# A state-space layer inside a four-layer kernel: dt products between channel tiles, output transposes ahead of the last chunk, a root without a table

### What is the reference?

```python
def mamba2_block(x, W_in, conv_w, conv_b, dt_bias, A_log, D, norm_w, W_out, W_lin, b_lin):
    # x: (1, 2048, 128); D_INNER 256, D_STATE 64, 4 heads of 64, chunks of 128
    zxbcdt = x @ W_in
    z, xBC, dt = jnp.split(zxbcdt, [D_INNER, D_INNER + CONV_DIM], axis=-1)
    xp = jnp.pad(xBC, ((0, 0), (D_CONV - 1, 0), (0, 0)))
    conv = conv_b + sum((xp[:, k:k + L, :] * conv_w[:, k] for k in range(D_CONV)))
    xBC = jax.nn.silu(conv)
    xh, Bmat, Cmat = jnp.split(xBC, [D_INNER, D_INNER + D_STATE], axis=-1)
    dt = jax.nn.softplus(dt + dt_bias)
    A = -jnp.exp(A_log)
    ...
    dA = jnp.einsum('bclh,h->bhcl', dtc, A)
    A_cum = jnp.cumsum(dA, axis=-1)
    ...
    Y = (Y_diag + Y_off + xh * D[:, None]).reshape(Bsz, L, D_INNER)
    Y = Y * jax.nn.silu(z)
    Y = Y * jax.lax.rsqrt(jnp.mean(Y * Y, axis=-1, keepdims=True) + EPS) * norm_w
    out = Y @ W_out
    return out @ W_lin + b_lin
...
# layer 1, attention: only the two score vectors matter here
s1 = jnp.einsum('nhc,hc->nh', (h @ W1.T + b1).reshape(n, HEADS, C), a1)
s2 = jnp.einsum('nhc,hc->nh', (h @ W2.T + b2).reshape(n, HEADS, C), a2)
...
# the whole
x = x + L0_gnn(layernorm(x), adj);  x = x + L0_ffn(layernorm(x))      # L0_ffn is mamba2_block
x = x + L1_gnn(layernorm(x), adj);  x = x + L1_ffn(layernorm(x))
x = x + L2_gnn(layernorm(x), adj);  x = x + L2_ffn(layernorm(x))
x = x + L3_gnn(layernorm(x), adj);  x = x + L3_ffn(layernorm(x))
```

### What does the change do?

In the front part the dt products are issued after the first channel tile of the convolution input instead of before it. VectorE adds the linear bias and three of the first tile's six taps ahead of the dt arithmetic and three behind it, and ScalarE takes the two Exp ahead of the second tile's copies. At the end of the layer the first three output chunks are transposed before the last chunk's result is awaited, and ScalarE copies them ahead of the last chunk's square. The attention vectors of layer 1 are multiplied there too, into the end of bank 7, followed by eight filler products (`keep_busy`). The root of the mean square no longer uses ScalarE's Sqrt: VectorE makes a first guess from the bits of the number and refines it in three Newton rounds.

```diff
@@ -174,6 +174,7 @@
         CONV_ORDER = (2, 0, 1)
         RZ = 3
         WARM = 2
+        EARLY = 3
         HALF_N = N // 2
         TAPS = ((0, 0), (0, 1), (1, 0), (0, 2), (1, 1), (1, 2))
         Z_BESIDE = 5
@@ -187,7 +188,7 @@
         alog_exp = sem("alog_exp")
         rowin_ready = sem("rowin_ready"); row_ps = sem("row_ps"); E_ready = sem("E_ready"); G_ps = sem("G_ps")
         M_ready = sem("M_ready"); xdt_ready = sem("xdt_ready"); y_ps = sem("y_ps"); y_done = sem("y_done")
-        h_ready = sem("h_ready"); s_ps = sem("s_ps"); sq_done = sem("sq_done"); yrms_var = sem("yrms_var"); yrms_sqrt = sem("yrms_sqrt")
+        h_ready = sem("h_ready"); s_ps = sem("s_ps"); sq_done = sem("sq_done")
         yT_ps = sem("yT_ps"); yT_ready = sem("yT_ready"); mo_ps = sem("mo_ps"); mo_read = sem("mo_read")
 
 
@@ -665,6 +666,18 @@
                     gather(1, i, jt)
 
 
+            def attention_vectors(a, q, bank):
+
+                u = ps[:, bank, BLK - 8:BLK]
+                if q == 2:
+                    for k, (w, av) in enumerate((("W1n", "A1"), ("W2n", "A2"))):
+                        mm(u[:, 2 * k:2 * k + 2], W[w][:], W[av][:], start=True, stop=True, skip_group_check=True)
+                        i = mm(u[:, 4 + 2 * k:6 + 2 * k], W["b12"][:, k:k + 1].broadcast_to([P, P]), W[av][:],
+                               start=True, stop=True, skip_group_check=True)
+                else:
+                    i = mm(u[:, 0:2], W["W3WT"][:], W["a3"][:], start=True, stop=True)
+                i.then_inc(a["u_ps"], 1)
+
             def mamba():
                 pe.wait_ge(agg_read, 9)
                 keep_busy(0, 16)
@@ -677,13 +690,12 @@
                 i.then_inc(front_ps, 1)
                 pe.wait_ge(xnT_ready, 2 * NB)
 
-                for c in range(T):
-                    i = mm(ps[:, 5, c * NH:(c + 1) * NH], tok(c), W["win"][:, DIN:DIN + NH],
-                           start=True, stop=True, skip_group_check=True)
-                i.then_inc(front_ps, 1)
-
                 for u, m in enumerate(CONV_ORDER):
                     if u == 1:
+                        for c in range(T):
+                            i = mm(ps[:, 5, c * NH:(c + 1) * NH], tok(c), W["win"][:, DIN:DIN + NH],
+                                   start=True, stop=True, skip_group_check=True)
+                        i.then_inc(front_ps, 1)
                         pe.wait_ge(wol_ready, 1)
                         pe.wait_ge(dt_read, 1)
                     if u == 2:
@@ -765,9 +777,14 @@
                     mm(ps[:, 4 + c % 2, DIN:2 * DIN], CT[:, c * P:(c + 1) * P], Hst[:, c % 2, :],
                        start=True, stop=True, skip_group_check=True).then_inc(y_ps, 1)
 
-                pe.wait_ge(y_done, T)
                 for c in range(T + 2):
                     if c < T:
+                        if c == 2:
+                            pe.wait_ge(y_done, T - 1)
+                        if c == EARLY:
+                            attention_vectors(A1, 2, 7)
+                            keep_busy(6, 8)
+                            pe.wait_ge(y_done, T)
                         if c >= 3:
                             pe.wait_ge(yT_ready, c - 2)
                         for k in range(2):
@@ -790,14 +807,8 @@
                 if q == 6:
                     keep_busy(0, 8)
                 pe.wait_ge(x_ready, q)
-                if q == 2:
-                    for k, (w, av) in enumerate((("W1n", "A1"), ("W2n", "A2"))):
-                        mm(ps[:, 4, 2 * k:2 * k + 2], W[w][:], W[av][:], start=True, stop=True, skip_group_check=True)
-                        i = mm(ps[:, 4, 4 + 2 * k:6 + 2 * k], W["b12"][:, k:k + 1].broadcast_to([P, P]), W[av][:],
-                               start=True, stop=True, skip_group_check=True)
-                else:
-                    i = mm(ps[:, 4, 0:2], W["W3WT"][:], W["a3"][:], start=True, stop=True)
-                i.then_inc(a["u_ps"], 1)
+                if q == 6:
+                    attention_vectors(a, q, 4)
                 keep_busy(5, 14 if q == 2 else 12)
                 norm_transposes(q)
                 pe.wait_ge(xnT_ready, NB * (q + 1))
@@ -1338,11 +1349,11 @@
                         A(conv[m][:, b * BLK:(b + 1) * BLK], ps[:, 4 * (u % 2) + b, :], ACT.Identity,
                           bias=W["convb"][:, m:m + 1], scale=W["convw"][:, m, KC - 1:KC]).then_inc(raw_read, 1)
                 conv_input(0)
-                conv_input(1)
 
                 A(Aneg, W["alog"][:], ACT.Exp).then_inc(alog_exp, 1)
                 act.wait_ge(softplus_arg, 1)
                 A(small[:, 3, :], small[:, 2, :], ACT.Exp).then_inc(softplus_act, 1)
+                conv_input(1)
                 act.wait_ge(softplus_arg, 2)
                 A(small[:, 5, :], small[:, 4, :], ACT.Ln).then_inc(softplus_act, 1)
                 conv_input(2)
@@ -1383,11 +1394,10 @@
                     if c >= 2:
                         square(c - 2)
                 square(T - 2)
-                square(T - 1)
-                A(small[:, 11, T:2 * T], small[:, 11, 0:T], ACT.Copy).then_inc(sq_done, 1)
-                act.wait_ge(yrms_var, 1)
-                A(small[:, 11, 2 * T:3 * T], small[:, 11, T:2 * T], ACT.Sqrt).then_inc(yrms_sqrt, 1)
                 for c in range(T):
+                    if c == EARLY:
+                        square(T - 1)
+                        A(small[:, 11, T:2 * T], small[:, 11, 0:T], ACT.Copy).then_inc(sq_done, 1)
                     act.wait_ge(yT_ps, c + 1)
                     if c >= 3:
                         act.wait_ge(mo_ps, c - 2)
@@ -1757,15 +1767,17 @@
                     return u.rearrange("p (c h) -> p c h", h=NH)
 
 
+                dve.wait_ge(xn_act, XN_ACT[1] + T // 3)
+                dve.wait_ge(xn_ready, XN_DVE[2])
+                din(V.tensor_tensor(x[:, :, :], x[:, :, :], W["blin"][:].unsqueeze(1).broadcast_to([P, T, D]), ALU.add))
+                dve.wait_ge(consts, 4)
+                convolve(0, TAPS[:3])
                 dve.wait_ge(front_ps, 2)
                 V.tensor_tensor(h4(v[0]), h4(ps[:, 5, 0:T * NH]), W["dtb"][:].unsqueeze(1).broadcast_to([P, T, NH]), ALU.add).then_inc(dt_read, 1)
                 dve.wait_ge(dt_read, 1)
                 din(V.tensor_scalar(v[1], v[0], -1.0, None, ALU.mult))
                 V.tensor_tensor(v[2], v[0], v[1], ALU.min).then_inc(softplus_arg, 1)
-                dve.wait_ge(xn_act, XN_ACT[1] + T // 3)
-                din(V.tensor_tensor(x[:, :, :], x[:, :, :], W["blin"][:].unsqueeze(1).broadcast_to([P, T, D]), ALU.add))
-                dve.wait_ge(consts, 4)
-                convolve(0)
+                convolve(0, TAPS[3:])
                 dve.wait_ge(softplus_act, 1)
                 V.tensor_scalar(v[4], v[3], 1.0, None, ALU.add).then_inc(softplus_arg, 1)
                 dve.wait_ge(softplus_arg, 2)
@@ -1829,9 +1841,14 @@
                     V.tensor_tensor(sz[:, c, :], sz[:, c, :], yscr[:, 1, :], ALU.mult).then_inc(y_done, 1)
                 dve.wait_ge(sq_done, 1)
                 k = small[:, 11, :]
-                V.tensor_scalar(k[:, T:2 * T], k[:, T:2 * T], 1.0 / DIN, EPS, ALU.mult, ALU.add).then_inc(yrms_var, 1)
-                dve.wait_ge(yrms_sqrt, 1)
-                newton_rsqrt(k[:, T:2 * T], k[:, 2 * T:3 * T], k[:, 3 * T:4 * T], k[:, 0:T])
+                u, r, h = k[:, T:2 * T], k[:, 3 * T:4 * T], k[:, 2 * T:3 * T]
+                din(V.tensor_scalar(u, u, 1.0 / DIN, EPS, ALU.mult, ALU.add))
+                din(V.tensor_scalar(r.bitcast(I32), u.bitcast(I32), 1, None, ALU.arith_shift_right))
+                din(V.tensor_scalar(r.bitcast(I32), r.bitcast(I32), -1.0, float(0x5f3759df), ALU.mult, ALU.add))
+                for _ in range(3):
+                    din(V.tensor_tensor(h, r, r, ALU.mult))
+                    din(V.scalar_tensor_tensor(h, h, -0.5, u, ALU.mult, ALU.mult))
+                    din(V.scalar_tensor_tensor(r, h, 1.5, r, ALU.add, ALU.mult))
                 for c in range(T):
                     if c:
                         dve.wait_ge(mo_read, c)
@@ -1894,10 +1911,10 @@
                 groups = N // span
                 dve.wait_ge(a["u_ps"], a["turn"])
                 if q == 2:
-                    V.tensor_copy(W["WVu"][:, D:D + 4], ps[:, 4, 0:4])
-                    i = V.tensor_copy(W["vbias"][:, D:D + 4], ps[:, 4, 4:8])
+                    V.tensor_copy(W["WVu"][:, D:D + 4], ps[:, 7, BLK - 8:BLK - 4])
+                    i = V.tensor_copy(W["vbias"][:, D:D + 4], ps[:, 7, BLK - 4:BLK])
                 else:
-                    i = V.tensor_copy(W["WVu3"][:, D:D + 2], ps[:, 4, 0:2])
+                    i = V.tensor_copy(W["WVu3"][:, D:D + 2], ps[:, 4, BLK - 8:BLK - 6])
                 i.then_inc(a["u_ready"], 1)
                 norm(q)
                 for t in range(T):
```

### What did one profiled run look like?

One profiled execution on the slowest core, in us unless ns is written; L12 is line 12 of the kernel. 1 busy time (PEld: TensorE's weight loads), 2 busy tenths in 40 slices (PEclk: granted clock), 3 DMA queues, 4 the chain that ended last, 5 costly groups with the idle time before them and its releaser, 6 DMA issues.

```text
span 1458.0 us, 18214 instructions
## 1 busy us (share of the span) xinstructions
PE 1244.7 (85%) x6549; PEld 672.4 (46%) x6562; DVE 1255.5 (86%) x2412; ACT 990.1 (68%) x1194; POOL 684.6 (47%) x264
## 2 busy tenths in 40 slices
PE   5879988788999899997998877777777789977995
PEld 4446566787777677774544211211111222212453
DVE  7787777988667766788898899999999999999998
ACT  2065337675334334445554899999999999999994
POOL 0005600000000000004300499999999999999995
PEclk9989999999999999999999999999999999999998
DMA  9600000000000000000000622323223232220001
GB/s 378 226 5 11 1 30 1 1 2 1 1 1 1 1 1 1 1 1 1 1 1 1 205 109 87 116 87 115 101 102 113 89 115 87 116 87 1 1 1 29
DMA packets 19792, 81.21 MB, mean 56 GB/s; under 512 B 5371, under 2 KB 9347, under 8 KB 10627
## 3 DMA queue, kind: packets, MB, share of 16 engines
q1 hardware_dynamic: 18838, 73.76, 13.8%
q10 hardware_dynamic: 864, 6.29, 1.1%
HBM read 76.47 MB, written 1.47 MB: 53 GB/s over the span
## 4 chain that ended last, share of the span: by engine, by line
issue 49%; DVE 24%; PE 19%; ACT 5%; DMA 1%; POOL 1%; DVEq 0%; ACTq 0%; POOLq 0%
DVE mask L2390 17%; PE ps L842 5%; PE ps L1226 3%; PE ps L642 1%; PE ps L1215 1%; PE ps L760 1%; PE ps L1133 1%; DMA arena<-in_adjT 1%; ACT w_w1e L1590 1%; PE ps L765 1%; PE ps L692 1%; PE ps L740 1%; PE ps L757 1%; DVE mask L1685 1%; DVE stats L1660 1%
## 5 line engine op out<-in xcount | busy, mean ns | idle before, releaser
L2390 DVE SCALAR_TENSOR_TENSOR mask<-ps,w_Wt,mask 128x1024 f32<-128x1024 f32 x426 | 508.1, 1275 | 1.5 <-PE ps L1120 1.5
L1573 ACT ACTIVATE ps<-ps,wstep 128x1024 f32<-128x1024 f32 x486 | 495.6, 1105 | 11.2 <-PE ps L1120 8.4
L1120 PE MATMUL ps<-arena,seld 96*128 96x512 bf16 x972 | 291.0, 384 | 76.7 <-ACT ps L1573 72.5
L552 POOL TENSOR_SCALAR arena<-arena,w_Wt 128x2048 f32<-128x2048 f32 x50 | 271.5, 5429 | 4.9
L515 POOL PARTITION_ALL_REDUCE arena<-arena x2 | 0.7, 370 | 484.8 <-DVE arena L1912 484.8
L842 PE MATMUL ps<-arena,xn 128*128 128x195 bf16 (+1 forms) x768 | 188.1, 279 | 29.5 <-DVE XT L1969 21.7
L1120 PEld LDWEIGHTS ps<-arena,seld 96*128 96x128 bf16 x972 | 65.1, 98 | 274.8 <-ACT ps L1573 247.8
L1120 PE MATMUL ps<-arena,selx 96*128 96x512 bf16 x544 | 163.2, 384 | 30.5 <-DVE mask L2390 27.4
L1433 ACT ACTIVATE xn<-arena 128x1024 bf16<-128x1024 f32 (+1 forms) x128 | 118.6, 933 | 61.8 <-PE ps L842 61.6
L842 PE MATMUL ps<-arena,XT 128*128 128x195 bf16 (+1 forms) x640 | 158.0, 287 | 0.0
L546 POOL TENSOR_TENSOR arena<-arena,mask 128x2048 f32<-128x2048 f32 x25 | 113.1, 4525 | 3.7
(11 more groups left out here) (421 smaller groups left out, 2256.3 us busy)
## 6 DMA issues: line engine op xcount, KB each, us to landing
mask<-dif_dram SPq DMA_DIRECT2D x25, 1024.0 KB, 4.6
xn<-dif_dram SPq DMA_DIRECT2D x13, 1024.0 KB, 4.5
arena<-dif_dram SPq DMA_DIRECT2D x13, 1024.0 KB, 4.6
arena<-in_adjT SPq DMA_DIRECT2D x10, 1024.0 KB, 8.5
arena<-in_adjT ACTq DMA_DIRECT2D x6, 1024.0 KB, 14.3
arena<-arena SPq DMA_DIRECT2D x12, 128.0 KB, 2.4
x<-in_x SPq DMA_DIRECT2D x1, 1024.0 KB, 7.6
w_w1e<-in_w1e SPq DMA_DIRECT2D x1, 1024.0 KB
```

The costliest lines, as they stand in the source:

```text
L552: pool.tensor_scalar(pool_max, pool_max, W["Wt"][:, 3, D - KP + k + 1:D - KP + k + 2], None, ALU.max).then_inc(pool_step_d, 1)
L1120: m = mm(ps[:, bank + b, :], sel.broadcast_to([3 * GF, P]), xg[:, g, c * BLK:(c + 1) * BLK], start=start, stop=True, skip_group_check=True)
L1573: A(state, state, ACT.Relu, bias=wstep[:, f, d + 1:d + 2]).then_inc(chain_act, 1)
L2390: V.scalar_tensor_tensor(dst, src, w, dst, ALU.add, ALU.max).then_inc(max_step, 1)
```

### How long did it take before?

| what | value |
| --- | --- |
| median of 3 runs | 1462.23 us (1458.95 to 1463.03) |
| the profiled execution: its own time | 1459.73 us |
| the profiled execution: its span | 1458.0 us |
| mean granted TensorE clock | 0.977 of full speed |
| PE busy | 1244.7 us (85%) |
| DVE busy | 1255.5 us (86%) |
| ACT busy | 990.1 us (68%) |
| POOL busy | 684.6 us (47%) |

### What was expected?

VectorE was taken to carry the time in the front part. Front 3.5, first updates and tiles 2.0 and attention vectors 1.1 us sum to 6.6 us, passed on by later stages: 1455.6 us, range 1451 to 1460.5.

### Did it help?

Change in run time: -0.47%.

| | before | after |
| --- | --- | --- |
| median us (6 runs each) | 1460.97 (1458.95 to 1463.45) | 1455.07 (1453.03 to 1456.3) |
| profiled execution: its own time, us | 1459.73 | 1453.03 |
| profiled execution: span, us | 1458.0 | 1451.3 |
| mean granted TensorE clock | 0.977 | 0.98 |

The ratio of the times is 0.9953 (95% interval 0.9941 to 0.9966, which is 5.0 to 8.6 us): the kernel became 5.9 us faster by the medians. The profiled execution after the change is the fastest of its six; its span is 6.7 us shorter than that of the profiled execution before.

What follows compares the result with a forecast made beforehand.

Steps and rivals of the forecast that it cites:

- The front: Front part, up to the chunk loop: VectorE's taps start 3.6 to 5 us earlier, first tile ends 3.0 to 3.7 earlier; 3.5 us.
- without larger gaps: VectorE behind the first channel tile: no larger idle gaps, so everything behind that tile follows its earlier end; 3.5 us.
- The first updates: End of the layer: first update at 191.4 instead of 192.02 us, sixteen tiles end near 201.7 instead of 203.7; 2.0 us.
- The attention vectors: End of the layer: they no longer make VectorE wait 1.21 us; some 1.1 us of that is kept.
- the table load that the next norm's root now needs: Before the next layer norm's Sqrt: the load falls into ScalarE's idle time; no size of its own given.
- Later stages: Everything behind the changed layer: should pass on the 6.6 us, since the stages follow one another.
- The way to slower: TensorE's clock stays half behind small products: twelve tiles cost 6.6 us, VectorE starves 4 us; 1466 us. Slower: chance 0.07.

### Why the time came out as forecast

The kernel became 5.9 us faster by the medians (ratio 0.9953, 0.9941 to 0.9966; 1460.97 to 1455.07 us); 1455.6 us had been forecast. There are two causes of about the same size. The first is the order in the front part of the state-space layer: with the dt products behind the first channel tile VectorE begins its taps 4.8 us sooner and the second tile's taps 3.6 us sooner, and with this alone the kernel ran at a ratio of 0.9974 (0.9962 to 0.9986). The second is the end of the layer: from the last chunk's result to the next norm's tokens it took 16.91 instead of 20.36 us, and alone it ran at 0.9974 (0.9961 to 0.9986). The two ratios multiply to 0.9948.

- **The front: 3.5 us forecast; 3.6 us on VectorE, 4.5 us at the last chunk in the profiled pair, 3.8 us by the ratio of the front part alone.** The prediction held that VectorE carries the time there, starts its taps 3.6 to 5 us sooner, waits up to 0.8 us for the dt products and so ends the first tile 3.0 to 3.7 us sooner. All of that is in the trace: taps at 84.52 instead of 89.35 us, 0.49 us of waiting, 3.6 us for the end of the first tile and 3.62 us for the second tile's taps. Missed was one gap: VectorE was said to be without larger gaps, but in the profiled execution of the kernel before it waited 2.17 us for TensorE ahead of the loop over chunks, against 1.01 us after the change. There TensorE's products of the third tile had run at a granted clock of 0.55 (nearly all at 1.2 GHz), behind 2.87 us in which it had waited for VectorE to free the banks, and ScalarE ended its copies at 104.37 us; after the change they ran at 1.00 and the copies ended at 99.60 us. The 0.9 us between 3.6 and 4.5 us are this wait, and they are not a gain of the new order: from the second tile's taps to the last chunk's result the kernel before took 89.69 us and the changed one 88.80, but the kernel with the old front part and the new end took 88.79 too, and three kernels with the new front part took 89.45 to 89.47, with half-speed products of TensorE a few us further on (granted clock 0.54 to 0.58). The stretches, of the kernel before and then of the changed one:

```profile
96.90:103.60 6.70, 6.70 (x9) 2.78 (x10) 6.49 (x10) 3.50 (x6) 0.00 (x0) 0.55 0.00 0
```

```profile
93.20:98.00 4.80, 4.77 (x12) 1.79 (x10) 4.59 (x9) 4.61 (x7) 0.00 (x0) 1.00 0.00 0
```

- **The first updates: 2.0 us forecast, 2.28 us measured** (0.67 us to the first update, 1.61 us between first and last). The forecast had twelve short VectorE operations of 0.21 us and then VectorE's own pace from the first tile, because products would be ready and TensorE kept busy. Both came: the operations took 2.52 us (184.32 to 186.84), and the updates 9.75 us from first to last instead of 11.36. The early work is enough for it, since with the old root put back into the changed kernel first to last stayed at 9.75 us; whether the tiles done ahead or the busy TensorE do it was not run apart. But it is not the only way, and beside Newton's root neither the fillers nor a full clock are needed: Newton's root without any early work, with TensorE idle for 1.89 us and at half clock behind it, also had 9.75 us. The old root had kept ScalarE from its copies for a table load of 1.28 us and the Sqrt; with a Sqrt whose result nothing reads put beside Newton's root, and no early work, TensorE waited 1.77 us for the copies and the slow start returned (11.88 us). The Trainium skill (ScalarE: Activation LUTs, "What ACT_TABLE_LOAD costs") puts a switch of tables at 1283 ns for the load plus about 1380 ns of drain; the load's 1.28 us agrees, the drain doesn't appear, and the measurement decides: in the kernel before, the copy ended at 188.85 us and the load ran from 188.86 to 190.14 us, with the Sqrt at 190.16 us. The two remedies overlap: with the early work in place Newton's root is worth 0.21 us (16.91 against 17.12 us from the last chunk to the next norm).
- **The attention vectors: 1.1 us forecast, 1.17 us measured** (from the last update to the next norm's tokens, 4.98 against 3.81 us). VectorE's idle 1.21 us before their copy is gone, and the table load that the next norm's root now needs ran at 195.32 us, while the root came at 198.85 us, as forecast.
- **Later stages: said to pass all of it on; the runs neither show it nor refute it to better than a microsecond or two.** At the next norm's tokens the changed kernel was 7.96 us ahead; behind the attention of layer 1 it was 6.52 us ahead and at the end 6.7 us. That attention took 142.25 instead of 140.81 us with a granted clock of 0.95 instead of 0.96, and of 0.57 instead of 0.79 in its stretch from 222 to 230 us. Over all nine kernels it took 139.95 to 140.59 us where its mean clock was 0.98 (four kernels), 140.81 to 141.33 us at 0.96 (three) and 142.25 and 142.75 us at 0.95 (two). So the loss goes with the half-speed stretches that fall into it. That the change puts them there is not shown: with only the old root put back into the changed kernel it took 140.59 us. Each of these is one execution.

So the sum was right in its parts: 3.6, 2.28 and 1.17 us make 7.0 us against 6.6 forecast. That the time itself was met to half a microsecond is partly luck, as two small differences offset each other. The 6.6 us were taken from 1462.23 us, the median of three runs, where six runs had 1460.97; and the gain by the medians is 0.7 us under the forecast, though the interval of 5.0 to 8.6 us does not tell the two apart.

The way to slower that was named, TensorE's clock falling behind the small products and staying there, did not occur in the changed kernel at the end of the layer, where the clock was 1.00. In the front it fell behind the dt products, as before (0.59 from 88.9 to 91.0 us), and the second tile's products began at half speed; they still came ahead of VectorE, whose taps of the second tile followed the dt arithmetic without a wait.

### What carries over to other kernels?

Before explaining the last microsecond of a gain, look at the same distance in every kernel that shares the code: here 0.9 us looked like a gain of the new order, and a kernel with the old order took the shorter time as well. A wait that TensorE's clock makes in one execution belongs to that execution. A table load costs its 1.28 us where other work queues behind it on ScalarE (with the copies already made ahead of it, it cost 0.21 us together with the longer root); either move that work ahead of it or take the function off the engine, and don't count both. A gain measured at the next stage's entry is not yet a gain of the kernel: here 1.4 of 8.0 us went in the stage behind, with the granted clock.

### What did the runs show of the hardware that was not expected?

The half-speed stretches of TensorE do not sit at fixed instructions. The kernel before ran its 32 dt products of four columns in 3.74 us; a kernel with three extra VectorE fills behind the dt arithmetic, whose program is the same up to that point, took 6.99 us for them, at a granted clock of 0.50:

```profile
81.60 6.99 PE L681 MATMUL ps<-w_win,XT 128*128 128x4 f32 x32
```

That moved its start of the taps from 89.35 to 93.15 us, nearly as much as the whole front part of the change gains, the other way. Further on, the same eight products of 256 columns took 1.99 to 2.00 us in six of the nine kernels and 3.32 to 3.57 us in three. The Trainium skill (TensorE: Matmul & The Clock Gate, "What's actually happening") says that the monitor behind the clock runs freely and that one kernel can differ between runs; these executions agree with it, and a difference of one or two us read from one profile should be checked against the clock of its stretch first.
